# Writing out GpSimd's gather programs of three edge stages and reading their indices from resident tables

## What was changed

The GpSimd programs of the three edge stages no longer use `pipeline`: a plain Python loop writes out every step. Step numbers are then integers, every wait compares with a constant, and the `hold` is dropped. Each gather reads its index column straight from `src_i` or `ids_s`. The index rings, the copies into them and the semaphore `idx_made` are gone, with them ScalarE's part `index` in `edges01` and `edges3` and GpSimd's `tensor_copy` in `edges2`. Sizes, rings, data and all other engines' programs stay.

```diff
+def unrolled(part, steps=CHUNKS, ring=RING):
+
+    for k in range(steps):
+        part(Step(0, k, ring))
...
@@ edges01
                         def gather(un):
-                            wait(pool, idx_made, un.n + 1)
                             wait(pool, z_made, un.n + 1 - RING)
-                            hold(pool)
...
+                                    tile = (h * UNITS + un.n) * TPC + q
                                     pool.indirect_dma_start(sent_x[:, un.s, q, h, :], None, a["x"],
-                                                            bass.IndirectOffsetOnAxis(idx[:, un.s, h, q:q + 1], 0)
+                                                            bass.IndirectOffsetOnAxis(src_i[:, tile:tile + 1], 0)
                                                             ).then_inc(got[un.s], 16)
-                        pipeline(pool, [(gather, 0)], UNITS, RING)
+                        unrolled(gather, UNITS)
...
-                        def index(un):
-                            wait(act, got[un.s], un.landed_before(2 * TPC - 1))
-                            act.copy(idx[:, un.s], src_halves[:, :, bass.ds(un.n * TPC, TPC)]).then_inc(idx_made, 1)
-
...
-                        pipeline(act, [(index, 0), (move_early, 3), (bias, 4), (lift, 5), (expo, 4), (front1, 3), (store1, 6), (store0, 8)], UNITS, RING)
+                        pipeline(act, [(move_early, 3), (bias, 4), (lift, 5), (expo, 4), (front1, 3), (store1, 6), (store0, 8)], UNITS, RING)
@@ edges2
                         def gather(ch):
-                            wait(pool, got[ch.s], ch.landed_before(TPC))
-                            pool.tensor_copy(idx[:, ch.s], src_i[:, bass.ds(ch.n * TPC, TPC)]).then_inc(idx_made, 1)
-                            wait(pool, idx_made, ch.n + 1)
                             wait(pool, v_made, ch.n + 1 - RING)
-                            hold(pool)
                             for t in range(TPC):
+                                tile = ch.n * TPC + t
                                 pool.indirect_dma_start(kv_g[:, ch.s, t, :], None, kv_tab,
-                                                        bass.IndirectOffsetOnAxis(idx[:, ch.s, t:t + 1], 0)
+                                                        bass.IndirectOffsetOnAxis(src_i[:, tile:tile + 1], 0)
                                                         ).then_inc(got[ch.s], 16)
-                        pipeline(pool, [(gather, 0)])
+                        unrolled(gather)
@@ edges3
                         def gather(ch):
-                            wait(pool, idx_made, ch.n + 1)
                             wait(pool, z_made, ch.n + 1 - RING)
-                            hold(pool)
                             for t in range(TPC):
+                                tile = ch.n * TPC + t
                                 pool.indirect_dma_start(b_g[:, ch.s, t, :], None, b_tab,
-                                                        bass.IndirectOffsetOnAxis(idx[:, ch.s, t:t + 1], 0)
+                                                        bass.IndirectOffsetOnAxis(ids_s[:, tile:tile + 1], 0)
                                                         ).then_inc(got[ch.s], 16)
-                        pipeline(pool, [(gather, 0)])
+                        unrolled(gather)
...
-                        def index(ch):
-                            wait(act, got[ch.s], ch.landed_before(TPC))
-                            act.copy(idx[:, ch.s], ids_s[:, bass.ds(ch.n * TPC, TPC)]).then_inc(idx_made, 1)
-
...
-                        pipeline(act, [(index, 0), (first, 4), (second, 4), (store, 5)])
+                        pipeline(act, [(first, 4), (second, 4), (store, 5)])
```

More of the change, by code:

```diff
@@ L872, in edges01 @@
                 be = sb("e0_be", [P, 1], F32, ctx)
-                idx = sb("e0_idx", [P, RING, 2, TPC], I32, ctx)
                 sent_x = sb("e0_x", [P, RING, TPC, 2, D], F32, ctx)
@@ L905, in edges01 @@
                       (be[D:P, :], a["L0_We_bias"].rearrange("(p o) -> p o", o=1))], "e0w")
-                (idx_made, z_made, y_made, cap_made, u_made, w_made, den_made, r_made, t_made, m_made, scanned, flipped0,
-                 copied0) = (sem("e0_" + n) for n in ("si", "sz", "sy", "sc", "su", "sw", "sd", "sr", "st", "sm", "ss", "sf", "so"))
+                (z_made, y_made, cap_made, u_made, w_made, den_made, r_made, t_made, m_made, scanned, flipped0,
+                 copied0) = (sem("e0_" + n) for n in ("sz", "sy", "sc", "su", "sw", "sd", "sr", "st", "sm", "ss", "sf", "so"))
                 flat_made, fresh_made, summed, topped, flipped1, copied1, ids_made, sided = (
@@ L917, in edges01 @@
                 keep_s_streams = keep["s"].rearrange("(j u) -> j u", j=J)
-                src_halves = src_i[:, :].rearrange("p (h t) -> p h t", h=2)
                 ids_quarters = ids_s[:, :].rearrange("p (j t) -> p j t", j=J)
@@ L1129, in edges2 @@
                 heads = sb("e2_heads", [P, P], F32, ctx)
-                idx = sb("e2_idx", [P, RING, TPC], I32, ctx)
                 q_g = sb("e2_qg", [P, RING, TPC, P], F32, ctx)
@@ L1147, in edges2 @@
                 load([(we[:, :], a["L2_We"]), (heads[:, :], a["heads"])], "e2w")
-                names = ("idx", "q", "k", "v", "qf", "qk", "al", "fresh", "edge", "top", "last", "rel", "low", "drop", "pr", "fade",
+                names = ("q", "k", "v", "qf", "qk", "al", "fresh", "edge", "top", "last", "rel", "low", "drop", "pr", "fade",
                          "pv", "num", "den", "flip", "copy")
-                (idx_made, q_made, k_made, v_made, filled, qk_made, al_made, fresh_made, edge_made, top_made, last_made,
+                (q_made, k_made, v_made, filled, qk_made, al_made, fresh_made, edge_made, top_made, last_made,
                  rel_made, low_made, drop_made, pr_made, fade_made, pv_made, num_made, den_made, flipped, copied) = (
@@ L1331, in edges3 @@
                 b2, b2v = column("e3_b2", a["L3_eb2"], ctx)
-                idx = sb("e3_idx", [P, RING, TPC], I32, ctx)
                 a_g = sb("e3_ag", [P, RING, TPC, P], F32, ctx)
@@ L1345, in cols @@
                     return tile_cols(ap[:, t // 2 * 2 * P:(t // 2 + 1) * 2 * P], t % 2, 2)
-                names = ("idx", "fold", "a", "z", "af", "zs", "h1", "z2", "h2", "scan", "flip", "copy")
-                (idx_made, folded, a_made, z_made, filled, zs_made, h1_made, z2_made, h2_made, scanned, flipped, copied) = (
+                names = ("fold", "a", "z", "af", "zs", "h1", "z2", "h2", "scan", "flip", "copy")
+                (folded, a_made, z_made, filled, zs_made, h1_made, z2_made, h2_made, scanned, flipped, copied) = (
                     sem("e3_s" + n) for n in names)
```

## The computation

```python
# layer 0: one row of x (64 floats) per edge
sent = jnp.take(nodes, senders, axis=0)
edge_feat = mish(sent + edges @ We_kernel + We_bias)
aggr = jax.ops.segment_sum(edge_feat, receivers, num_segments=num_nodes)
# layer 1: segment sum, max and mean of edge_attr by src; no gather
# layer 2: attention; k and v rows (256 floats together) per edge
kj = k[src] + e
vj = v[src] + e
# layer 3: one row (128 floats) per edge, in the order of src
edge_in = jnp.concatenate([h[row], h[col], dist], axis=1)
e = jax.nn.silu(edge_in @ eW1 + eb1)
e = jax.nn.silu(e @ eW2 + eb2)
agg = jax.ops.segment_sum(e, row, num_segments=h.shape[0])
```

## Where the time went without the edit

| what | value |
|---|---|
| three runs | 5344.61, 5352.12, 5357.76 us |
| span of the profiled execution | 5341.9 us |
| TensorE busy | 3302.0 us (62%) |
| VectorE busy | 4120.2 us (77%), 8252 instructions |
| ScalarE busy | 1894.5 us (35%), 4270 instructions |
| GpSimd busy | 3629.3 us (68%), 3613 instructions |
| GpSimd's copies to `e_idx` in `edges2` | 71.8 us, 202 copies |

### Its profile

How to read it: one execution, slowest core, us unless ns; L and a number is a source line. 1 busy time by engine, 2 the same in 40 slices (tenths; PEclk the granted TensorE clock), 3 DMA queues, 4 the chain that set the end, 5 groups by cost and what they waited for, 6 DMA issues and landing times. The chain is left out here.

```text
span 5341.9 us, 83956 instructions
## 1 busy us (share of the span) xinstructions
PE 3302.0 (62%) x16492; PEld 2136.2 (40%) x16492; DVE 4120.2 (77%) x8252; ACT 1894.5 (35%) x4270; POOL 3629.3 (68%) x3613
## 2 busy tenths in 40 slices
PE   3355555553555555543688888888864566666655
PEld 2355554553333333322345444444533333333333
DVE  8566666664888888865499999999983577777773
ACT  8211111111444444411155555555541344444442
POOL 6677777776777777630477777777751777777773
PEclk9999999999655555555699999999985788888996
DMA  1233333333776767620366666666640566656552
GB/s 44 50 75 75 76 75 74 77 75 86 219 229 222 228 221 228 223 69 3 115 187 187 187 188 188 188 188 187 187 133 18 147 173 177 172 174 177 173 175 56
DMA packets 707460, 765.03 MB, mean 143 GB/s; under 512 B 259480, under 2 KB 539160, under 8 KB 707416
## 3 DMA queue, kind: packets, MB, share of 16 engines
q1 hardware_dynamic: 417496, 396.15, 26.5%
q0 software_dynamic: 121952, 207.85, 15.1%
q10 hardware_dynamic: 167968, 160.55, 8.7%
HBM read 474.65 MB, written 289.52 MB: 143 GB/s over the span
## 5 line engine op out<-in xcount | busy, mean ns | idle before, releaser
L1164 POOL DMA_INDIRECT e_kv<-kv_tab,e_idx x808 | 903.9, 1119 | 368.6 <-issue 195.6
L548 POOL DMA_INDIRECT rec_s<-r_rec,r_place_i x808 | 822.3, 1018 | 249.1 <-issue 230.8
L1359 POOL DMA_INDIRECT e_bg<-b_tab,e_idx x808 | 817.0, 1011 | 255.5 <-issue 222.2
L932 POOL DMA_INDIRECT e_x<-in_x,e_idx x707 | 734.5, 1039 | 237.2 <-issue 212.9
L510 PE MATMUL r_got<-r_seen,r_hot_t 128*128 128x25 f32 x1616 | 379.8, 388 | 450.6 <-issue 330.0
L510 PEld LDWEIGHTS r_got<-r_seen,r_hot_t 128*128 128x128 f32 x1616 | 360.0, 328 | 466.8 <-issue 333.3
L452 DVE SCALAR_TENSOR_TENSOR r_junk<-r_row,key,consts 128x128 bf16<-128x128 int32 x808 | 237.7, 349 | 347.3 <-DMA r_row<-in_src_flat 347.3
L1442 DVE SCALAR_TENSOR_TENSOR e_bg<-e_wd,weight_s,e_bg 128x128 f32<-128x128 f32 x808 | 230.7, 347 | 255.6 <-DMA e_bg<-b_tab,e_idx 255.6
L529 ACT CAST r_hot_t<-r_flip 128x512 f32<-128x512 bf16 x202 | 118.2, 585 | 769.7 <-PE r_flip L495 769.7
L1399 PE MATMUL e_z<-e_h,e_w 128*128 128x512 f32 x404 | 274.1, 766 | 156.5 <-ACT e_h L1419 156.5
L1214 PE MATMUL e_alp<-e_qk,e_heads 128*128 128x512 f32 x404 | 242.8, 685 | 156.8 <-DVE e_rel L1305 153.2
(11 more groups left out here) (325 smaller groups left out, 8943.4 us busy)
## 6 DMA issues: line engine op xcount, KB each, us to landing
run<-e_rows ACTq DMA_DIRECT2D x404, 256.0 KB
run<-e_rows ACTq DMA_DIRECT2D x202, 260.0 KB
r_row<-in_src_flat SPq DMA_DIRECT2D x202, 256.0 KB
q_rows<-e_zero SPq DMA_DIRECT2D x101, 512.0 KB
a_rows<-e_zero SPq DMA_DIRECT2D x101, 512.0 KB
e_qg<-q_rows SPq DMA_DIRECT2D x202, 256.0 KB
e_ag<-a_rows SPq DMA_DIRECT2D x202, 256.0 KB, 4.0
e_keep<-keep_d SPq DMA_DIRECT2D x303, 128.0 KB
```

Of the source, the lines that this page charges most:

```text
L548: pool.indirect_dma_start(rec_s, bass.IndirectOffsetOnAxis(place_i[:, ch.s, t:t + 1], 0), rec[:, ch.s, t, :], None).then_inc(sent[ch.s], 16)
L932: pool.indirect_dma_start(sent_x[:, un.s, q, h, :], None, a["x"], bass.IndirectOffsetOnAxis(idx[:, un.s, h, q:q + 1], 0)).then_inc(got[un. ...
L1164: pool.indirect_dma_start(kv_g[:, ch.s, t, :], None, kv_tab, bass.IndirectOffsetOnAxis(idx[:, ch.s, t:t + 1], 0)).then_inc(got[ch.s], 16)
L1359: pool.indirect_dma_start(b_g[:, ch.s, t, :], None, b_tab, bass.IndirectOffsetOnAxis(idx[:, ch.s, t:t + 1], 0)).then_inc(got[ch.s], 16)
```

## Measured

New time over old: 1.0046, so close to no change.

The changed kernel takes 5377.93 us (median), the kernel before 5351.24 us in the same comparison: a ratio of 1.0046, with a 95% interval of 1.0033 to 1.0060. By that ratio it is slower by about 25 us, half a per cent.

What follows compares the result with a forecast made beforehand. GpSimd was taken to pace `edges3`, loads and the TensorE and ScalarE chain to limit `edges01`, VectorE to bound `edges2`. Gains of 40 + 25 + 4 = 69 us took 5352 to about 5283 us, range 5220 to 5348 us.

Steps and rivals of the forecast that it cites:

- The 25 us expected in `edges01`: In `edges01`, removing stretching at 0.098 us for each of 707 gathers gives 69 us; 25 us of it was counted.
- loads and the chain behind them: In `edges01`, loads and the chain through TensorE and ScalarE were to catch the gain early, leaving 25 of 69 us.
- the largest term: In `edges3`, gathers freed of the loop's register waits, holds and branches were to gain 40 us, as some stretching stays.
- The quiet stretch: Twenty-four gathers written out without a loop, 1.248 us apart, none stretched, taken as the pace `edges3` and `edges01` could approach.
- the 55 us: In `edges3`, 0.068 us for each of 808 gathers at a pace of 1.248 us; 40 us of it was counted.
- The 4 us allowed for it: In `edges2`, removed copies and their handshake free GpSimd, but VectorE bounds the stage: a gain of 4 us at most.
- ScalarE's removed copies: Copies taken from ScalarE were said to be off the path; no gain was counted for them.
- The danger named: Fetching 2323 written-out gathers while the DMA is busy adds 0.06 us to each in `edges01` and `edges3`: about 5443 us.
- that rival: The same slower case by instruction fetching, about 5443 us; slower by over 0.3% was given a chance of 0.06.

## Review

### Why the prediction was wrong

**The main cause of the loss is an address.** The kernel was predicted to gain 69 us and lost about 25 us. Taking the index ring of the first edge stage, `edges01`, away moved the other buffers of the stage by 128 bytes, and with them `keep0`, the ring that receives a 128 KB broadcast load in each unit. Moving only the ring in the unchanged program, with all its loops and copies, costs as much as the whole change (ratio 1.0050, interval 1.0034 to 1.0067, against 1.0046). Leaving the ring allocated but unused in the changed program gives all of it back (5353.83 us; ratio 0.9994, interval 0.9982 to 1.0005), so the rewritten gather programs themselves are worth nothing measurable. With `keep0` and the gathered rows and attributes ahead of it at their new place, and all later buffers at the old one, the ratio is 1.0048. The failing step is a term left at nothing: the prediction took the removed buffers to be free, and had neither a term nor a rival for what moves when they go.

**How it reaches the time.** In `edges01` SyncE issues transfers almost without a pause, and its `keep0` load stands behind two 512 KB clearing stores of the unit before. The issue takes 2.68 us in the mean before and 2.91 us after in the middle of the stage. Over 100 units the issues of this load add up to 25.6 us more, SyncE's chain from its first `keep0` load to its last grows from 970.1 to 995.5 us, and the stage, from its first gather to the first of `edges2`, from 1307.8 to 1332.3 us. With the clearing stores moved ahead of the stage, the same issue takes 0.54 us and the stage 1278.9 us. That run also takes their traffic out of the stage, so it shows that SyncE's transfers set the pace, and not whether their issue or the load on the DMA engines does.

**The 25 us expected in `edges01` could not come.** The prediction's view that loads and the chain behind them would catch GpSimd's gain there early was right in kind. But GpSimd was ahead in the kernel before: its last gather started 25.9 us before SyncE's last `keep0` load. The pace setter was SyncE, which the change relieved of nothing, so a faster gather would only have run further ahead. The prediction read VectorE and the DMA share, named TensorE and ScalarE, and did not look at SyncE's issues.

**The step that gave the largest term failed too: stretched gathers do not come from the loop.** The prediction compared 1.316 us a gather in `edges3` with 1.248 us in a quiet stretch of written-out gathers, laid most of the difference to register waits, holds and branches, and counted 40 us. That GpSimd sets the pace of `edges3` was right, but the loop costs it nothing: with the loop gone the gathers of `edges3` spread over 1063.3 us, against 1062.1 us before. In `edges01`, with the addresses of before and the program written out, they spread over 949.6 us, against 950.0 us. The quiet stretch was no measure of the loop, as it was also a stretch in which VectorE hardly worked (busy 3.38 of 30 us). Here are GpSimd and VectorE in the changed kernel around one stretched gather of `edges01`:

```profile
1822.35 1.19 POOL L935 DMA_INDIRECT e_x<-in_x,src_i  x1 [0.30 <-issue]
1823.85 1.68 POOL L935 DMA_INDIRECT e_x<-in_x,src_i  x1 [0.30 <-issue]
1825.83 0.94 POOL L935 DMA_INDIRECT e_x<-in_x,src_i  x1 [0.30 <-issue]
```

```profile
1822.03 0.69 DVE L1089 TENSOR_TENSOR e_t<-e_w,e_r 128x512 f32<-128x512 f32 x1
1822.76 0.69 DVE L1093 TENSOR_TENSOR e_m<-e_t,e_y 128x512 f32<-128x512 f32 x1
1823.49 1.28 DVE L1098 TENSOR_TENSOR_SCAN e_scan<-e_keep,e_scan,e_m 128x512 f32<-128x512 bf16 x1
1824.69 0.15 DVE L1105 COPY ids_s<-e_rec 128x8 int32 x1
```

The 1.68 us gather starts inside the scan and ends 0.76 us after it, at 1825.53 us; the scan reads both its tensors from SBUF. It is the same in `edges2`: a 1.51 us gather starts at 3019.90 us, inside the scan that makes `e_den` from two SBUF tensors, and ends 0.76 us after that scan, at 3021.41 us. This is the Trainium skill's rule (GPSIMD Engine Reference, section Specifications): GpSimd's SBUF interface is shared with VectorE and contended by instructions with two SBUF inputs. The traces agree, with 1.68 and 1.51 us for a gather of 0.94 us. They agree in `edges3` of the changed kernel too. There 198 gathers begin inside the scan `e_scan<-e_keep,e_scan,e_h`, whose two tensors lie in SBUF, and 135 of them take over 0.98 us and end 0.75 us (median) after the scan; 199 begin inside the scan `e_af<-e_keep,e_af,e_ap`, about as long, whose second tensor lies in PSUM, and none is stretched. The time beyond 0.944 us adds up to 56.2 us in the stage, 54.8 us before: that is the size of the 55 us that the prediction worked out and laid for the most part to the loop. No run here took such an operation away, so that the time would go with it is not shown.

**What held.** In `edges2` VectorE bounds the stage (1148.12 of 1150 us busy), and GpSimd, freed of its copies, now waits 289.7 us for TensorE. The gathers there spread over 1335.6 us instead of 1343.3 us, and nothing of it shows at the end: between the start of the first gather there and the last of `edges3` the two kernels differ by 0.6 us. The 4 us allowed for it were harmless. ScalarE's removed copies were off the path in `edges01`, as said: with copy and wait put back the ratio is 0.9999. The danger named, that fetching written-out instructions would slow each gather by 0.06 us, did not come: the median gather of `edges01` and `edges3` stays at 944 ns. The time rose as in that rival, but for another reason.

**What stays open.** Why a load into `keep0` is slower from byte 80096 than from byte 80224 of a partition isn't settled. The Trainium skill (DMA: Bandwidth & Descriptors, "How a descriptor splits into AXI transactions") says of reads that a descriptor (one contiguous piece of a transfer) which starts off a 256-byte boundary pays for the bytes between that boundary and its start. The places are 224 and 96 bytes past such a boundary, so the direction is the same, but the load writes `keep0`, and no run here shows that it is this. The later buffers at their new place within 512 bytes cost 0.23% (1.0011 to 1.0035) when `keep0` is in its old one. Which of them does it was not tried. One that the traces single out is `rows1`, from which ScalarE's stores read pieces of 512 bytes: such a packet takes 27.2 ns in the kernel before and 28.1 ns in the changed one, 27.2 ns with `keep0` alone low and 28.0 ns in the kernel in which all but `keep0` moved. Whether the later buffers add to the loss when `keep0` is moved too stays open: the ratios say no (1.0048 without them, 1.0046 with them), the stage times of single traces say 7 us (1325.4 and 1332.3 us).

### What to carry to other kernels

When a change removes or resizes a buffer, keep its bytes allocated in one variant, or shift the others in the kernel before: a difference of half a per cent can be the layout and not the change. Before counting a gain on one engine, sum the issue times of each queue over a unit of work, and see which engine reaches the end of the stage last; an engine that only issues transfers is not counted as busy and can still be the one that sets the pace. Take the undisturbed time of an instruction only from a stretch in which its neighbours do the same work.

### What the runs showed of the hardware

- The issue of one and the same 128 KB load on SyncE took 0.54 us with little ahead of it in the queue and 2.5 to 2.8 us (medians) behind two stores of 512 KB. In the first case the traffic of the stores was gone too.
- Moving the SBUF buffer of that load by 128 bytes, with the gathered rows and attributes ahead of it, was worth 0.2 us of that issue in each unit and 0.48% of the kernel; moving those two without it was worth nothing (ratio 1.0001).
- Of 198 gathers of GpSimd that began within a VectorE scan with two SBUF inputs, 135 were stretched and ended 0.75 us (median) after the scan, up to 1.9 us after their own start. Of 199 that began within a scan with one input in PSUM, none was.
- A GpSimd program of 2323 written-out gathers ran at the same pace as the loop: 949.6 against 950.0 us for 707 of them at equal addresses of the stage's buffers, 1063.3 against 1062.1 us for 808 in `edges3`.
